# Attention over looped batches: units taken two at a time

**Profiler page.** How to read it: one execution, slowest core, us unless ns; L and a number is a source line. 1 busy time by engine, 2 the same in 40 slices (tenths; PEclk the granted TensorE clock), 3 DMA queues, 4 the chain that set the end, 5 groups by cost and what they waited for, 6 DMA issues and landing times.

```text
span 301.4 us, 5992 instructions
## 1 busy us (share of the span) xinstructions
PE 282.2 (94%) x1958; PEld 228.4 (76%) x1958; DVE 229.4 (76%) x580; ACT 217.3 (72%) x574; POOL 118.3 (39%) x215
## 2 busy tenths in 40 slices
PE   5897999999999999999999995899999999999991
PEld 5886878787777878777778763588788887887880
DVE  2898697867467767468774739788999989399986
ACT  3767667877477776578774959669998877768960
POOL 2796395533235424235242468954311013010001
PEclk9999999999999999999999999999999999999997
DMA  7910600000000000000000020233121110221221
GB/s 214 390 67 1 207 7 2 0 2 0 2 0 0 0 0 0 0 0 0 0 0 0 2 72 0 79 132 128 49 65 43 36 35 0 71 70 39 70 70 35
DMA packets 7763, 14.23 MB, mean 47 GB/s; under 512 B 944, under 2 KB 1968, under 8 KB 7744
## 3 DMA queue, kind: packets, MB, share of 16 engines
q1 hardware_dynamic: 7456, 13.67, 14.0%
q10 hardware_dynamic: 288, 0.32, 0.3%
HBM read 13.43 MB, written 0.56 MB: 46 GB/s over the span
## 4 chain that ended last, share of the span: by engine, by line
PE 75%; DVE 14%; ACT 5%; issue 2%; POOL 1%; DMA 1%; SPq 1%; DVEq 0%; ACTq 0%; POOLq 0%
PE Rb L623 21%; PE S L623 14%; PE Tb L896 11%; PE Ob L676 9%; PE Tb L663 8%; PE S L651 8%; DVE QK L959 2%; PE Tb L623 1%; DVE big L959 1%; ACT Pr L457 1%; DMA V<-in_wq 1%; DVE xn L981 1%; DVE xn L974 1%; ACT V L589 1%; PE Rb L783 1%
## 5 line engine op out<-in xcount | busy, mean ns | idle before, releaser
L314 POOL TENSOR_SCALAR Pr<-Pr,rden 128x256 f32<-128x256 f32 x128 | 58.9, 479 | 89.6 <-DVE rden L1058 89.6
L457 ACT ACTIVATE Pr<-S,nm 128x256 f32<-128x256 f32 x128 | 58.8, 479 | 0.0
L589 ACT ACTIVATE V<-S,cols_sb 128x512 f32<-128x512 f32 x64 | 43.4, 690 | 12.6 <-PE S L623 7.5
L623 PE MATMUL S<-xn2T,big 128*128 128x512 f32 x192 | 46.5, 391 | 0.0
L959 DVE TENSOR_TENSOR QK<-V,QK 128x512 fp32r<-128x512 f32 x64 | 41.7, 698 | 4.4 <-ACT QK L595 4.3
L896 PE MATMUL Tb<-QK,big 128*128 128x512 f32 x180 | 43.7, 392 | 0.0
L623 PEld LDWEIGHTS S<-xn2T,big 128*128 128x128 f32 x192 | 35.8, 188 | 7.3
L1046 DVE TENSOR_REDUCE mx<-S 128x4 f32<-128x1024 f32 x32 | 39.1, 1223 | 2.2 <-PE S L651 0.8
L896 PEld LDWEIGHTS Tb<-QK,big 128*128 128x128 f32 x180 | 33.5, 188 | 7.3 <-issue 0.3
L595 ACT ACTIVATE QK<-V 128x512 fp32r<-128x512 f32 x64 | 38.8, 636 | 0.0
L663 PE MATMUL Tb<-ident,Pr 128*128 128x128 f32 x256 | 33.7, 274 | 3.4 <-POOL Pr L314 3.4
(11 more groups left out here) (166 smaller groups left out, 416.0 us busy)
## 6 DMA issues: line engine op xcount, KB each, us to landing
Wraw<-in_w_t SPq DMA_DIRECT2D x16, 256.0 KB, 2.9
Pr<-cw_scratch SPq DMA_DIRECT2D x16, 256.0 KB, 3.2
Wraw<-in_wv SPq DMA_DIRECT2D x2, 512.0 KB, 8.4
PT<-in_wk SPq DMA_DIRECT2D x1, 768.0 KB, 6.6
acc<-in_wout SPq DMA_DIRECT2D x1, 512.0 KB, 9.6
V<-in_wq SPq DMA_DIRECT2D x1, 384.0 KB, 5.0
x_sb<-in_x SPq DMA_DIRECT2D x1, 384.0 KB, 7.0
yT<-in_ctx_t SPq DMA_DIRECT2D x1, 384.0 KB, 7.9
```

Source lines behind the costliest of these rows:

```text
L314: last = pool.tensor_scalar(Pr[:, p % 2, h, q, :], Pr[:, p % 2, h, q, :], rden[:, p % 4, h * QT + q:h * QT + q + 1], 1.0, ALU.mult, ALU.mult)
L457: last = act.activation(Pr[:, p % 2, h, q, :], S[:, p % 2, h, q * M:(q + 1) * M], ACT.Exp, bias=nm[:, p % 4, i:i + 1], scale=SCALE, accum_ ...
L589: act.activation(Hf[:, f, :], Hb[f], ACT.Gelu, bias=b1_sb[:, place(u)[0] * FC + f:place(u)[0] * FC + f + 1]).then_inc(gelu_done, 1)
L623: last = pe.matmul(dst, a, b_, start=n == 0, stop=n == len(steps) - 1)
```

**Timings so far.**

- device time, median of 3 runs: 303.85 us (303.38 to 305.39)
- profiled execution, its own time: 303.29 us
- its span in the profile: 301.4 us
- TensorE (PE) busy: 282.2 us, 94%
- VectorE (DVE) busy: 229.4 us, 76%
- ScalarE (ACT) busy: 217.3 us, 72%
- GpSimd (POOL) busy: 118.3 us, 39%
- share of the chain that ended last: PE, DVE, ACT: 75%, 14%, 5%
- mean granted TensorE clock: 0.995

**Computes.**

```python
B, N, DIM, M, HEADS, DH = 4, 256, 128, 256, 16, 64
q = _split_heads(_layernorm(x) @ Wq) * DH ** -0.5
k, v = (_split_heads(t) for t in jnp.split(context @ Wkv, 2, axis=-1))
k = jnp.concatenate((nk, k), axis=-2)          # one null key and value ahead
v = jnp.concatenate((nv, v), axis=-2)
sim = jnp.einsum('bhid,bhjd->bhij', q, k)
attn = jax.nn.softmax(sim, axis=-1)
out = jnp.einsum('bhij,bhjd->bhid', attn, v)
out = out.transpose(0, 2, 1, 3).reshape(b, -1, INNER) @ Wout
# then layer norm, residual, and the experts
```

**Patch.** In the looped batches (0 to 2) the units are taken by twos. TensorE's order for a pair is: transposes of the first unit, a query/key product, transposes of the second unit, a quarter of the value product, a query/key product, the weighted sums of both units back to back, then the scores of two later units back to back. The value product is written to the scores bank `S[:, 0, 0, :]` instead of `Rb`, and so waits for the exponentials of an even unit; the projection goes to `Ob` instead of `Rb`. The weighted sums of two units lie side by side in `Ob` and are copied out by one instruction of twice the width on ScalarE and one on VectorE. One more unit's exponentials and its scaling come before the loop, and unit 0's weighted sums move from the end of the body before to the body itself. The last batch keeps its order, apart from these seams.

```diff
--- before.py
+++ after.py
@@ -193,6 +193,10 @@
         ON_POOL = 12
+        def later(b, p):
+            return (b, p) if p < UNITS else (b + 1, p - UNITS)
         def place(u):
             return u % E, u // E
@@ -338,6 +342,7 @@
                 last = pool.tensor_tensor(wout_s[:, 1, c:c + 2, :], wout_raw[:, c:c + 2, :],
                                           wout_s[:, 0, c:c + 2, :].bitcast(F32), ALU.subtract)
             last.then_inc(wout_lo, 1)
+            scale(0, 3)
             for t in range(0, TILES, 2):
@@ -368,29 +373,31 @@
                 pool.wait_ge(gap_ok, c + 1)
                 pool.tensor_tensor(ge[:], euler[:], gd[:], ALU.pow).then_inc(ge_ok, 1)
-            def body(b, last):
+            def body(b):
+                for j in range(1, UNITS // 2):
+                    for p in (2 * j + 2, 2 * j + 3):
+                        scale(*later(b, p))
+                    if j == 1:
+                        pool.wait_ge(v_mm, VP * (b + 1))
+                        pool.sem_inc(pool_past, 1)
+                        for r in range(2):
+                            pool.tensor_copy(ctxV[:, r, :, :], ctxT[:, r, :, bass.ds((b + 1) * M, M)]).then_inc(ctxV_ok, 1)
+                scale(b + 1, 2)
+                scale(b + 1, 3)
+            def last_body(b):
...
             with pool.Fori(0, B - 1) as b:
-                body(b, False)
-            body(B - 1, True)
+                body(b)
+            last_body(B - 1)
             gap(0)
             tail_power(1, 0)
@@ -476,7 +483,13 @@
                 act.wait_ge(pv_done, UNITS * b + p + 1)
                 act.activation(O[:, 0, p, :], Ob[:, 0:N], ACT.Copy).then_inc(o_hi, 1)
+            def o_pair(b, p):
+                act.wait_ge(pv_done, UNITS * b + p + 2)
+                act.activation(O[:, 0, p:p + 2, :].rearrange("p c n -> p (c n)"), Ob[:, :], ACT.Copy).then_inc(o_hi, 2)
+            act.sem_inc(y_sb, 1)
             wq_part(0)
             ctx_part(ld_ctx0, slice(0, M), ctx0_hi)
             xnT_part(0)
@@ -509,6 +522,7 @@
             probabilities(0, 0)
             exps(0, 2, 2)
             probabilities(0, 1)
+            exps(0, 3, None)
             def input_transposed(c, bank):
@@ -533,52 +547,60 @@
                         act.wait_ge(wraw_ok[h // 2 % RAW], 32 * (h // 2 // RAW + 1))
                     act.activation(part(h, 0), raw(h), ACT.Copy).then_inc(w_hi, 1)
-            def body(b, last):
-                def next_probabilities(p):
+            def value_copy(b, j):
+                i = (j + 2) % VP
+                c = b if j < 2 else b + 1
+                values(c, i, S[:, 0, 0, :])
+            def y_copy(b, bank):
+                act.wait_ge(out_mm, b + 1)
+                act.sem_inc(act_past, 1)
+                act.activation(yT[:, bass.ds(N * b, N)], bank[:, 0:N], ACT.Copy).then_inc(y_sb, 1)
+            def body(b):
+                for j in range(UNITS // 2):
+                    if j:
+                        probabilities(b, 2 * j)
+                        exps(*later(b, 2 * j + 2), None)
+                        qk_part(b + 1, 2 * j - 1, Rb[:, :])
+                        probabilities(b, 2 * j + 1)
+                        exps(*later(b, 2 * j + 3), None)
+                    value_copy(b, j)
+                    qk_part(b + 1, 2 * j, Rb[:, :])
+                    o_pair(b, 2 * j)
+                probabilities(b + 1, 0)
+                exps(b + 1, 2, None)
+                qk_part(b + 1, UNITS - 1, Rb[:, :])
+                probabilities(b + 1, 1)
+                exps(b + 1, 3, None)
+                y_copy(b, Ob)
+            def last_body(b):
...
             with act.Fori(0, B - 1) as b:
-                body(b, False)
-            body(B - 1, True)
+                body(b)
+            last_body(B - 1)
             def gelus(u):
@@ -664,16 +686,17 @@
                                                 Pr[:, p % 2, h, q, k * P:(k + 1) * P], ident[:, :])
                 last.then_inc(t_done, 1)
-            def attend(b, p):
+            def attend(b, p, first=None):
                 pe.wait_ge(pt_sb, UNITS * b + p + 1)
                 pe.wait_ge(pt_sb2, UNITS * b + p + 1)
                 pe.wait_ge(v_sb, VP * b + (2 if p < UNITS // 2 else 4))
-                pe.wait_ge(o_lo, UNITS * b + p + 1)
+                side = 0 if first is None else p - first
+                pe.wait_ge(o_lo, UNITS * b + p - side + 1)
                 for k in range(KT):
                     for h in range(2):
                         head = 2 * p + h
-                        last = pe.matmul(Ob[h * DH:(h + 1) * DH, 0:N], V[:, k, head * DH:(head + 1) * DH],
+                        last = pe.matmul(Ob[h * DH:(h + 1) * DH, side * N:(side + 1) * N], V[:, k, head * DH:(head + 1) * DH],
                                          PT[:, p % 2, h, k * N:(k + 1) * N], start=k == 0, stop=k == KT - 1)
                 last.then_inc(pv_done, 1)
@@ -751,8 +774,9 @@
             null_keys(range(4, 6))
             transposes(0, 1, None)
             null_keys(range(6, TILES))
-            attend(0, 0)
             pe.wait_ge(wv_lo, 2)
+            pe.wait_ge(ctx1_lo, CK)
+            pe.wait_ge(ns_ok, 2)
             def project(b, bank):
...
@@ -808,67 +832,65 @@
                     last = pe.transpose(Ob[0:E, t * P:(t + 1) * P], cw[:, t, :], ident[:, :])
                 last.then_inc(cwT_mm, 1)
-            def body(b, last):
-                def next_transposes(p):
-                    if p + 1 < UNITS:
-                        transposes(b, p + 1, None)
-                    elif not last:
-                        transposes(b + 1, 0, None)
+            def body(b):
+                for j in range(UNITS // 2):
+                    if j:
+                        transposes(b, 2 * j, None)
+                        pe.wait_ge(qk_lo, UNITS * (b + 1) + 2 * j - 1)
+                        qk(b + 1, 2 * j - 1, Rb)
+                        transposes(b, 2 * j + 1, None)
+                    pe.wait_ge(exp_done, UNITS * b + 2 * j + 3)
+                    value(b if j < 2 else b + 1, (j + 2) % VP, S[:, 0, 0, :])
+                    pe.wait_ge(qk_lo, UNITS * (b + 1) + 2 * j)
+                    qk(b + 1, 2 * j, Rb)
+                    if j == 0:
+                        pe.wait_ge(y_sb, b + 1)
+                    for p in (2 * j, 2 * j + 1):
+                        attend(b, p, 2 * j)
+                    pe.wait_ge(v_sb, VP * b + 3 + j)
+                    for p in (2 * j + 4, 2 * j + 5):
+                        scores(*later(b, p), None)
+                transposes(b + 1, 0, None)
+                pe.wait_ge(qk_lo, UNITS * (b + 2) - 1)
+                qk(b + 1, UNITS - 1, Rb)
+                transposes(b + 1, 1, None)
+                project(b, Ob)
+            def last_body(b):
...
             with pe.Fori(0, B - 1) as b:
-                body(b, False)
-            body(B - 1, True)
+                body(b)
+            last_body(B - 1)
             def up(u):
...
@@ -1071,6 +1093,12 @@
                 dve.wait_ge(o_hi, UNITS * b + p + 1)
                 lo_part(O[:, 1, p, :], Ob[:, 0:N], O[:, 0, p, :]).then_inc(o_lo, 1)
+            def o_pair(b, p):
+                low, high = (O[:, r, p:p + 2, :].rearrange("p c n -> p (c n)") for r in (1, 0))
+                dve.wait_ge(o_hi, UNITS * b + p + 2)
+                lo_part(low, Ob[:, :], high).then_inc(o_lo, 2)
             qk_part(0, 0, lead_banks[0])
             null_key()
             wk_part(1)
...
@@ -1185,47 +1214,57 @@
                     dve.wait_ge(cw_st, 16 * c)
                 dve.tensor_copy(cwT[:, :], Ob[0:E, :]).then_inc(cwT_ok, 1)
-            def body(b, last):
+            def body(b):
+                for j in range(UNITS // 2):
+                    if j:
+                        maxima(later(b, 2 * j + 2), None)
+                        probabilities(b, 2 * j)
+                        o_pair(b, 2 * j - 2)
+                        maxima(later(b, 2 * j + 3), None)
+                        qk_part(b + 1, 2 * j - 1, Rb[:, :])
+                        probabilities(b, 2 * j + 1)
+                        maxima(None, later(b, 2 * j + 2))
+                        maxima(None, later(b, 2 * j + 3))
+                    qk_part(b + 1, 2 * j, Rb[:, :])
+                maxima((b + 1, 2), None)
+                probabilities(b + 1, 0)
+                o_pair(b, UNITS - 2)
+                maxima((b + 1, 3), None)
+                qk_part(b + 1, UNITS - 1, Rb[:, :])
+                probabilities(b + 1, 1)
+                maxima(None, (b + 1, 2))
+                maxima(None, (b + 1, 3))
+            def last_body(b):
...
             with dve.Fori(0, B - 1) as b:
-                body(b, False)
-            body(B - 1, True)
+                body(b)
+            last_body(B - 1)
             def hidden(u):
```

(104 more changed lines are left out.)

**Predicted.** TensorE was taken to bound the loop over batches. Regrouping was to save 10.5 us over three batches and a new wait to cost 5 us, net 5.5 us off: 298.5 us, range 295.5 to 302.5.

**Effect.** The kernel needs nearly the same time, 0.41% more.

| | before | after |
|---|---|---|
| device time, median (20 runs each) | 304.62 us (303.11 to 306.26) | 305.75 us (304.16 to 307.73) |
| ratio after to before, 95% interval | | 1.0041 [1.0021, 1.0060] |
| profiled execution: own time, span | 303.29, 301.4 us | 307.48, 305.6 us |
| PE, DVE, ACT busy (share of the span) | 94%, 76%, 72% | 92%, 76%, 70% |
| mean granted TensorE clock of the profiled execution | 0.995 | 0.979 |

The kernel became 1.1 us slower (0.6 to 1.8 us by the interval) where 5.4 us less was forecast. A batch in the loop is 0.62 us shorter, not 1.8.

The account below looks back on a forecast made before the run.

Parts of the forecast that it names:

- TensorE bounds the loop: Loop over batches: TensorE's pieces touch between 85 and 122.8 us, so neither copies nor exponentials hold it up.
- grouping two units saves it 0.87 us: TensorE, each pair: fewer entries and exits between kinds of matmul save 0.87 us, 3.5 us a batch, 10.5 over three.
- entering the sums: TensorE's start of the weighted sums: 1.01 us against 0.87 for transposes, so 0.14 us; pairing drops one.
- entering the scores: TensorE's start of twelve half-height scores: worth 0.64 us but taking 0.91, so 0.27 us; pairing drops one.
- Leaving the scores: Query/key product after scores: 1.27 us against 0.96 us for nine matmuls, so 0.31 us; pairing drops one such exit.
- the exits: TensorE's leaving of the scores, per pair: one exit dropped (0.31 us), the other made 0.15 us cheaper, before transposes.
- The value product waits for the exponentials: Scores bank: exponentials end 3.65 us after the scores, TensorE has 3.1 us of work, so about 0.55 us idle.
- the term: Cost of the value product's wait for the even unit's exponentials: 9 x 0.55 = 5 us.
- The later waits come out with slack: Waits after the value product's, for copies and scaling on GpSimd (1.84 us a unit), were to cost nothing.
- Only the pairs matter: The sum counted savings and waits in three looped batches, with no term for the loop's entry or exit.
- The last batch starts with one unit's exponentials done: Last batch, behind the loop: one unit's exponentials already done at its start, little effect either way.

**Why the prediction was wrong.**

**It forecast the likeliest time as 298.5 us, 2% faster; the kernel ended 0.4% slower.** The main cause is measured: the value product, moved into the scores bank, waits for ScalarE's exponentials of the even unit. (A unit is two heads of a batch, and the looped batches take two at a time, a pair.) A pair takes 9.86 to 9.92 us with this wait. In a run in which neither it nor the wait for VectorE right behind it is left (half of those exponentials left out, and VectorE's order changed) it takes 8.93 us. So the wait costs 0.93 to 0.99 us in each of nine pairs, 8.5 us where 5 us was forecast, against 10.5 us that the new order saves on TensorE. That run took 298.58 us instead of 305.75 us (298.5 against 304.6 us at a like granted clock). The other 2.0 us are two waits at the ends of the loop, for which the forecast had nothing.

Step by step:

1. *TensorE bounds the loop, copies and exponentials do not hold it up, and grouping two units saves it 0.87 us, 3.5 us a batch.* The 3.5 us came out, but in part by luck. In the run without the two waits a pair takes 8.93 us; with it the batch sums to (three pairs) 26.8 us, and the fourth with the projection 11.8 us (from the sums at 70.92 in its chain to those at 82.73), 38.6 us against 42.07 us: 3.5 us less. But in the kernel before TensorE did wait once a batch, just behind the stretch that the prediction had read (85 to 122.8 us of the chain), for VectorE's low part to free `Rb`. Its waits between 35 and 185 us show it (us in total, times, longest):

```profile
PE Rb L623 <- DVE QK L959: 1.5, 3, 0.5
```

In the changed kernel the value product no longer goes to `Rb`, and this wait is gone. With the slower start behind it (1.65 against 1.58 us for the six matmuls) it was worth some 0.6 us a batch, so the regrouping itself saved about 2.9 us, 0.7 us for two units. In the sum, entering the sums was sized right (0.14 us: 2.02 less 1.88), entering the scores too high (0.19 us, not 0.27: 1.82 less 1.63). Putting weighted sums and scores back by turns cost 0.33 us a pair, as these two make. Leaving the scores was too high as well: 0.31 us for the query/key product counted its 1.27 us against 0.96 us, but in the kernel before it stands behind transposes in the units with a value product, and took 1.15 us there too, in three of the four units of a batch. No run took the exits alone. The Trainium skill has a reason why such a change costs anything ("TensorEngine Tiling (Array Packing)", Key Properties): changing the tiling mode, not just the tile, drains TensorE. This case agrees for half-width sums and half-height scores, by the figures above.

2. *The value product waits for the exponentials, which end 3.65 us after the scores; TensorE has 3.1 us of work, so 0.55 us of idle.* This is the step that failed, in its size. The 3.65 us was good: the value product starts 92.73 - 89.10 = 3.63 us after the scores. TensorE's own work ahead of it was 1.04 + 1.08 + 0.87 = 2.99 us, so the hole is 0.64 us in this pair. What the wait costs behind the hole was left out: in the chain the six value matmuls take 1.66 us behind it, against 1.38 to 1.41 us in the run without waits. Most of this is overlap that is lost: in the timeline of the run without waits they start at 88.97 us, 0.23 us before the transposes ahead of them end (88.17 + 1.03 us). 0.64 + 0.27 = 0.91 us, near the 0.93 us measured. Over nine pairs the term was 3.5 us too small.

3. *The later waits come out with slack.* Wrong once the first wait goes. When half of the even exponentials were left out, so that the value product did not wait at all, only 0.35 us a pair came back (9.51 us); the next query/key product waited for VectorE's low part, which was behind VectorE's copy of the weighted sums and a maximum. Taking that away too brought another 0.58 us a pair (8.93 us). The prediction had named copies and scaling among the later waits and had found slack in all of them. As a control, leaving out half of the odd unit's exponentials, which stand behind the value product's wait, changed nothing (305.80 us against 305.75 us): it is their place that counts, and not ScalarE's load.

4. *Only the pairs matter; the ends of the loop are free.* This step failed too. Nothing in the sum stood for them, and TensorE is idle for 1.06 us at the entry (TensorE waits for VectorE to have read the last null keys, which it had just made) and 0.95 us at the exit (the sums of unit 0 now come right behind the projection, in the same bank, and wait for its copy). Before, scores and other products lay between. With both waits moved, the exit's was gone and the entry's came back as 1.95 us; the kernel took 304.88 us.

5. *The last batch starts with one unit's exponentials done, little either way.* As forecast: in the profile of the run with half of the even exponentials left out (granted clock 0.996, same last batch) TensorE has the same waits there as in the kernel before: 1.0, 1.6, 0.95 and 0.83 us.

The ledger: three batches 0.62 us shorter (10.5 us saved, 8.5 us spent on the waits), -1.9 us; the ends of the loop, +2.0 us. So at an equal clock the trace accounts for about +0.1 us, and the medians say +1.1 us (interval 0.6 to 1.8). The profiled execution after has stretches at half clock that the one of before has not. In the table of stretches of the kernel after (columns as above: start:end, length, busy by engine, granted clock, DMA share, GB/s):

```profile
37.50:40.00 2.50, 1.44 (x14) 1.35 (x13) 1.64 (x8) 2.38 (x11) 1.22 (x3) 1.00 0.29 105
40.00:42.50 2.50, 2.50 (x6) 1.92 (x7) 1.60 (x4) 0.80 (x4) 2.50 (x5) 0.50 0.00 0
...
180.00:185.00 5.00, 5.00 (x36) 3.32 (x32) 2.88 (x11) 3.30 (x13) 1.28 (x3) 0.66 0.39 105
...
190.00:195.00 5.00, 4.35 (x21) 2.91 (x22) 4.59 (x18) 4.39 (x15) 4.03 (x8) 0.66 0.34 105
```

A granted clock of 0.50 is the lower of the two levels, 1.2 GHz. The first fall lies behind the idle at the entry of the loop, and six value matmuls took 2.82 us there instead of 1.65 us. Of the 20 executions after, 12 had a mean granted clock below 0.993, with a median of 306.7 us; the other 8 had 304.6 us. But the kernel before had such executions as well (in a later set 15 of 20, with 304.4 us; the other 5 had 303.1 us). So the lower clock costs the changed kernel about 2 us where it comes and the kernel before about 1.4 us. That leaves 1.5 us between the kernels at full clock (1.0 us against another set of the kernel before, with 303.6 us), of which the ledger explains only a small part; the start of the work varies by up to 0.8 us from one profile to the next, and one profile of each kernel cannot tell more. The remainder of about 1 us is open, and so is what sets off the falls: with the wait at the entry moved, all ten executions still had a mean granted clock of 0.990 or less.

**What to carry to other kernels.**

Where TensorE's pieces touch in the chain, regrouping matmuls of one kind pays (here about 0.7 us for two units of some 10 us), but the bank, the order of copies and the lead of each consumer must be counted anew, since the time saved on TensorE is taken from the slack of the other engines. Count a wait as the hole plus the overlap lost behind it (0.64 + 0.27 us here), look for the wait that stands behind the first one before believing what its removal would give, and test both by taking work out of one engine at the place in question and, as a control, at a place behind it. Read a whole period of the loop, not a stretch that ends before its one wait. Price the first and last pass of a loop as well as its middle: two waits of 1 us each, outside what repeats, were worth as much as all that the three batches had gained.

**What the runs showed of the hardware.**

VectorE's short instruction that makes `nm` from two SBUF tiles takes 0.16 us, but not always. In the run with the waits at the loop's entry and exit moved, VectorE's and GpSimd's timelines show:

```profile
45.21 2.36 DVE L1078 SCALAR_TENSOR_TENSOR nm<-mx,nsn 128x4 f32<-128x4 f32 x1 [0.17 <-DVE mx L1070]
47.60 0.16 DVE L1085 TENSOR_TENSOR t<-nm,nsn 128x4 f32<-128x4 f32 x1
```

```profile
44.75 2.80 POOL L349 TENSOR_TENSOR x_sb<-x_sb,rows_b 128x256 f32<-128x256 f32 x4
```

The first of VectorE's two ends at 47.57, with GpSimd's four instructions (47.55). In the run without the two waits (half of the even unit's exponentials left out, VectorE's order changed) the same instruction took 0.89 us, from 95.86 to 96.75, and GpSimd's copy of the context went from 95.56 to 96.75:

```profile
95.86 0.89 DVE L1076 SCALAR_TENSOR_TENSOR nm<-mx,nsn 128x4 f32<-128x4 f32 x1
```

```profile
95.56 1.19 POOL L385 CAST ctxV<-big 128x512 fp32r x2
```

These are the hold-ups that the profile calls "issue" on TensorE: the short instruction is late, so VectorE's copy of the transposes behind it is late, and the next transposes wait for it (1.95 and 0.39 us). The Trainium skill has the rule ("SBUF — State Buffer", Who interferes with whom): a VectorE instruction with two SBUF inputs contends with a GpSimd instruction that reads SBUF. Both cases agree with it. How long it is held differs: here until a row of four additions, or of two copies, had ended, but in the kernel before only for about one GpSimd instruction (2.81 / 4 = 0.70 us), though more of them followed:

```profile
41.84 0.77 DVE L1054 SCALAR_TENSOR_TENSOR nm<-mx,nsn 128x4 f32<-128x4 f32 x1
```

```profile
39.78 2.81 POOL L338 TENSOR_TENSOR wout_s<-acc,wout_s 128x256 fp32r<-128x256 f32 x4
```

What decides between the two is open. It was not tried by moving GpSimd's work, so the cause is read from the coinciding ends, not shown by an experiment. A kernel sped up at one place brings such instructions together that had passed each other before: with the wait at the loop's entry moved, VectorE's instruction came together with GpSimd's additions, and the idle came back longer than it had been.
